# Graph network kernel: who adds to the node sums in the layer-2 attention passes

**Profiler page.** How to read it: one execution, slowest core, us unless ns; L and a number is a source line. 1 busy time by engine, 2 the same in 40 slices (tenths; PEclk the granted TensorE clock), 3 DMA queues, 4 the chain that set the end, 5 groups by cost and what they waited for, 6 DMA issues and landing times. The chain is left out here.

```text
span 5234.8 us, 60063 instructions
## 1 busy us (share of the span) xinstructions
PE 3869.6 (74%) x16731; PEld 2961.0 (57%) x16731; DVE 3456.7 (66%) x6698; ACT 1886.9 (36%) x3980; POOL 3016.7 (58%) x3023
## 2 busy tenths in 40 slices
PE   0666667776498788866788887988888699855653
PEld 0566356665244666653566666866666587444442
DVE  8998845555687666667699986658999743222224
ACT  0000622222386333325466663436666443200001
POOL 2676767776777777740467761127776321077772
PEclk9755866666698777778899998998999899977777
DMA  1233144444201544452677773137877511233334
GB/s 49 45 97 80 25 124 133 133 131 80 60 3 23 141 130 128 130 93 90 190 222 226 230 208 93 42 108 224 235 229 225 162 63 76 107 105 105 105 106 64
DMA packets 281736, 630.51 MB, mean 120 GB/s; under 512 B 71564, under 2 KB 126192, under 8 KB 278256
## 3 DMA queue, kind: packets, MB, share of 16 engines
q0 software_dynamic: 159168, 436.21, 32.7%
q1 hardware_dynamic: 122288, 190.89, 11.4%
HBM read 560.35 MB, written 65.91 MB: 120 GB/s over the span
## 5 line engine op out<-in xcount | busy, mean ns | idle before, releaser
L1020 PE MATMUL edge_sums<-edge_rows,edge_hot 128*128 128x272 f32 (+2 forms) x3712 | 1252.6, 503 | 592.7 <-issue 251.0
L1020 PEld LDWEIGHTS edge_sums<-edge_rows,edge_hot 128*128 128x128 f32 x3712 | 918.8, 255 | 852.9 <-issue 499.0
L953 POOL DMA_INDIRECT edge_rows<-kv_rows,dst_index x928 | 877.8, 946 | 634.3 <-issue 258.9
L1030 DVE TENSOR_TENSOR l_acc<-l_acc,edge_sums 128x272 f32 (+2 forms) x928 | 395.3, 426 | 446.3 <-PE edge_sums L1020 423.2
L953 POOL DMA_INDIRECT edge_rows<-rel_rows,dst_other_index x464 | 438.6, 945 | 234.2 <-issue 137.7
L953 POOL DMA_INDIRECT begun_rows<-xl_rows,dst_index x464 | 443.1, 955 | 190.2 <-issue 134.0
L953 POOL DMA_INDIRECT edge_rows<-rows,src_index x464 | 438.7, 946 | 162.9 <-issue 131.9
L208 POOL DMA_INDIRECT table_src<-src_src_stage_all x333 | 413.7, 1242 | 158.2 <-issue 100.0
L1284 PE MATMUL edge_own_rows<-dst_x,edge_hot_t 128*128 x1856 | 463.4, 395 | 32.1 <-ACT edge_hot_t L984 21.1
L1284 PEld LDWEIGHTS edge_own_rows<-dst_x,edge_hot_t 128*128 128x128 f32 x1856 | 353.8, 196 | 93.9 <-issue 36.3
L1030 DVE TENSOR_TENSOR last_acc<-last_acc,edge_sums 128x256 f32 x232 | 97.8, 421 | 431.3 <-PE edge_sums L1020 431.3
(11 more groups left out here) (454 smaller groups left out, 6932.2 us busy)
## 6 DMA issues: line engine op xcount, KB each, us to landing
edge_where<-local_dst SPq DMA_DIRECT2D x174, 256.0 KB, 3.9
dst_rank_keys<-in_dst SPq DMA_DIRECT2D x85, 312.5 KB, 3.4
rel_rows<-nodes_out SPq DMA_DIRECT2D x25, 1024.0 KB, 3.8
edge_where<-local_src SPq DMA_DIRECT2D x58, 256.0 KB, 3.5
edge_rows<-kv_rows,dst_index POOLq DMA_INDIRECT x928, 4.0
kv_rows<-nodes_out SPq DMA_DIRECT2D x50, 260.0 KB, 2.0
edge_rows<-rows,src_index POOLq DMA_INDIRECT x464, 2.8
begun_rows<-xl_rows,dst_index POOLq DMA_INDIRECT x464, 2.9
```

The lines of the kernel that those rows point to most:

```text
L953: pool.indirect_dma_start(out=self.rows[:, h * U + b, 0:self.width], out_offset=None, in_=self.source[:, :], in_offset=bass.IndirectOffset ...
L1020: last = nc.tensor.matmul(sums[p % len(sums)][:, 0:width], self.hot[s % 2][:, 2 * (p % 4) + i, :], self.half(s)[:, 2 * (p % 4) + i, first: ...
L1030: nc.vector.tensor_tensor(into, into, sums[p % len(sums)][:, 0:width], ALU.add).then_inc(stored, 1)
```

**Timings so far.**

| what | value |
|---|---|
| median of three runs | 5238.32 us (5222.76 to 5240.02) |
| the profiled execution, time and span | 5236.61 us, 5234.8 us |
| granted TensorE clock, mean of the span | 0.82 |
| busy: TensorE, VectorE, ScalarE | 3869.6, 3456.7, 1886.9 us |
| the additions in question | 0.4 us each, 128x272 f32 |
| fetch of queries for four tiles (L1284), start to end | 1.9 us |
| five small activations that form the rescale, start to end | 1.6 us (2907.58 to 2909.16 us) |

**Task.**

```python
q = (xn @ wq[l] + bq[l]).reshape(n, H, DH)      # H = 8, DH = 32
k = (xn @ wk[l] + bk[l]).reshape(n, H, DH)
v = (xn @ wv[l] + bv[l]).reshape(n, H, DH)
scores = jnp.einsum('ehd,ehd->eh', q[dst], k[src]) * scale
m = jax.ops.segment_max(scores, dst, num_segments=n)
ex = jnp.exp(scores - m[dst])
z = jax.ops.segment_sum(ex, dst, num_segments=n)
attn = ex / z[dst]
agg = jax.ops.segment_sum(attn[:, :, None] * v[src], dst, num_segments=n)
```

**Change tried.** In the two passes, VectorE no longer adds. For each pair TensorE adds a third product to the same PSUM bank, identity times the node sums so far, and ScalarE copies the bank over the node sums. The product of pair n+1 by one-hot matrices is issued ahead of the identity product of pair n within a group. ScalarE's list gets copies at four places; of a chunk's first half the four copies stand ahead of `mark_by_act` of its second half. The `dot` false path stays as it is.

```diff
@@ VectorE, step_dot
-                if chunk(d):
-                    tiles = e.node_tiles(nc, dve, 2 * d)
-                    add(8 * d + 2, tiles[2])
...
                     fix(c, tiles[0])
                     weigh(2 * c + 1, 0)
-                    dve.wait_ge(fixed, c + 1)
-                    add(8 * c, tiles[0])
                     weigh(2 * c + 1, 1)
-                    add(8 * c + 1, tiles[1])
@@ TensorE
+            def pairs_on_sums(s, numbers):
+                pe.wait_ge(copied, copies * (s + 1))
+                pe.wait_ge(e.hotted, s + 1)
...
+                def products(n):
+                    p = 4 * s + n
+                    pe.wait_ge(weighed, 2 * s + n // 2 + 1)
+                    after(pe, stored, p - len(sums) + 1)
+                    for i in range(2):
+                        nc.tensor.matmul(sums[p % len(sums)][:, 0:width], e.hot[s % 2][:, 2 * n + i, :],
+                                         e.half(s)[:, 2 * n + i, first:first + width], start=(i == 0), stop=False)
+
+                def sums_so_far(n):
+                    p = 4 * s + n
+                    after(pe, stored, p)
+                    if p % 8 == 0:
+                        pe.wait_ge(fixed, p // 8 + 1)
+                    nc.tensor.matmul(sums[p % len(sums)][:, 0:width], k.ident[:, :], flat_tile(acc, nodes[n]),
+                                     start=False, stop=True).then_inc(summed, 1)
+
+                for at, n in enumerate(numbers):
+                    products(n)
+                    if at:
+                        sums_so_far(numbers[at - 1])
+                sums_so_far(numbers[-1])
...
-                    pairs(2 * d + 1, (0, 1))
+                    pairs_on_sums(2 * d + 1, (0, 1))
...
-                    pairs(2 * d + 1, (2,))
+                    pairs_on_sums(2 * d + 1, (2,))
...
-                    pairs(2 * d + 1, (3,))
+                    pairs_on_sums(2 * d + 1, (3,))
...
-                    pairs(2 * c, (0, 1, 2, 3))
+                    pairs_on_sums(2 * c, (0, 1, 2, 3))
@@ ScalarE
+            def keep(s, numbers):
...
+                for n in numbers:
+                    p = 4 * s + n
+                    act.wait_ge(summed, p + 1)
+                    nc.scalar.activation(flat_tile(acc, nodes[n]), sums[p % len(sums)][:, 0:width], ACT.Copy).then_inc(stored, 1)
+
+            def step_dot(f):
+                c, d = f - 1, f - 2
+                if chunk(c):
+                    pick(c)
+                if chunk(d):
+                    keep(2 * d + 1, (0, 1))
+                if chunk(c):
+                    e.mark_by_act(nc, act, 2 * c, summed)
+                    form(c)
+                if chunk(d):
+                    keep(2 * d + 1, (2,))
+                e.spot(nc, act, 2 * f + 2, expanded)
+                if chunk(d):
+                    keep(2 * d + 1, (3,))
+                if chunk(c):
+                    act.wait_ge(lowered, c + 1)
+                    nc.scalar.activation(raised_t[:, :], raised_t[:, :], ACT.Exp).then_inc(raised, 1)
+                    place(c)
+                e.spot(nc, act, 2 * f + 3, expanded)
+                if chunk(c):
+                    keep(2 * c, (0, 1, 2, 3))
+                    e.mark_by_act(nc, act, 2 * c + 1, summed)
```

More of the change, by code:

```diff
@@ L1181, in step_dot @@
             def step_dot(f):
-                c, d = f - 1, f - 2
+                c = f - 1
                 if chunk(f):
                     multiply(4 * f)
-                if chunk(d):
-                    tiles = e.node_tiles(nc, dve, 2 * d)
-                    add(8 * d + 2, tiles[2])
                 if chunk(c):
                     runs(c)
-                if chunk(d):
-                    add(8 * d + 3, tiles[3])
                 if chunk(f):
@@ L1196, in step_dot @@
                     links(c)
-                if chunk(d):
-                    tiles = e.node_tiles(nc, dve, 2 * d + 1)
-                    add(8 * d + 4, tiles[0])
                 if chunk(f):
                     multiply(4 * f + 2)
-                if chunk(d):
-                    add(8 * d + 5, tiles[1])
                 if chunk(c):
                     lower(c)
-                if chunk(d):
-                    add(8 * d + 6, tiles[2])
                 if chunk(f):
                     multiply(4 * f + 3)
-                if chunk(d):
-                    add(8 * d + 7, tiles[3])
-                if chunk(f):
                     fold(2 * f + 1)
@@ L1327, in pairs @@
                     e.add_pair(nc, pe, 4 * s + n, sums, stored, summed, first, width)
+            held = {}
+            def pairs_on_sums(s, numbers):
+                pe.wait_ge(copied, copies * (s + 1))
+                pe.wait_ge(e.hotted, s + 1)
+                if s not in held:
+                    held[s] = e.node_tiles(nc, pe, s)
+                nodes = held[s]
+                def products(n):
[17 more added lines that the diff above has]
+                sums_so_far(numbers[-1])
             def step_dot(f):
@@ L1417, in form @@
                 nc.scalar.activation(shape[:, :], k.ident[0:8, 0:8], ACT.Copy, scale=drop[:, 1:2]).then_inc(shaped, 1)
+            held = {}
+            def keep(s, numbers):
+                if s not in held:
+                    held[s] = e.node_tiles(nc, act, s)
+                nodes = held[s]
+                for n in numbers:
[24 more added lines that the diff above has]
+                    e.mark_by_act(nc, act, 2 * c + 1, summed)
             e.spot(nc, act, 0, expanded)
             e.spot(nc, act, 1, expanded)
+            if dot:
+                for f in range(CHUNKS + 2):
+                    step_dot(f)
+                return
             for f in range(CHUNKS + 1):
@@ L1424, in _ @@
                     pick(c)
-                    if dot:
-                        e.mark_by_act(nc, act, 2 * c, summed)
                     form(c)
@@ L1432, in _ @@
                     place(c)
-                    if dot:
-                        e.mark_by_act(nc, act, 2 * c + 1, summed)
                 e.spot(nc, act, 2 * f + 3, expanded)
```

**Effect.** Slower: a run takes 9.7% more time than it did.

The kernel after the change takes 5735.09 us (median of 8 runs, 5733.48 to 5749.22), the kernel before, run beside it, 5237.03 us (8 runs, 5213.09 to 5240.04). The ratio is 1.0965, 95% interval 1.0947 to 1.0982: about 500 us slower.

What follows compares the result with a forecast made beforehand. It took VectorE to bound the pass before and a loop from chunk to chunk afterwards: terms summing to 27.5 us, 6.3 more than now, taken as 5.6 for overlap; 58 x 5.6 = 325 us, so 5560 us, 5450 to 5660 us.

Steps and rivals of the forecast that it cites:

- a loop of waits: In layer 2's two attention passes: the odd half's marks wait for copies that need the weighing, chunk to chunk, 27.5 us.
- the sum of the loop: Six terms of a chunk, from the end of marking to the odd half's marks: 27.5 us, 6.3 more than before.
- two odd pairs with their identity products and copies: First term, on TensorE and ScalarE from the end of marking: 4.2 us a chunk.
- VectorE bounds the pass: Before the change: VectorE busy 617 of 730 us sets the pace; eight additions, 3.4 us a chunk, leave it.
- By busy time all three engines fit in 21 us: After the change: the work of VectorE, ScalarE and TensorE would each fit in 21 us a chunk; the order would not.
- The rival, 5170 us if the marks were never waited for: In the passes: TensorE alone sets the pace, about 20 us a chunk with the products; near 5170 us; chance of faster 0.06.
- The copy was mis-sized: On ScalarE: each of eight copies of 272 columns takes about 0.5 us, estimated between 0.4 and 1.15.
- The marks land on the loop: On ScalarE: the odd half's marks, 3.6 us, must follow the copies of the even half's four sums.
- Some overlap that I have not counted may take a microsecond: Discount on the chunk's summed terms: 5.6 us more a chunk taken in place of 6.3.
- multiply and fold: Term on VectorE after the fetch: 3.4 us a chunk, read as 2913.88 to 2917.56 less one addition.
- marks of the even half, rescale, copy: Term on ScalarE after the odd pairs: 3.6 + 1.6 + 0.5 us a chunk.
- start of the weighing to the end of the fourth copy: Term after VectorE's fold: weighing, four pairs with their products, the last copy, 8.2 us a chunk.

**Why the prediction was wrong.**

It forecast slower, 5560 us within 5450 to 5660 us; 5735 us were measured, so the direction held and the size did not. The main cause of the loss was forecast and is shown: a loop of waits, once a chunk, between TensorE and ScalarE. (A chunk is eight pairs of edge tiles in two halves, even and odd, and a pass has 29 of them. The marks are the one-hot matrices that ScalarE makes for TensorE's products; the weighing is VectorE's work on the values that the products sum.) ScalarE now has the odd half's marks behind the copies of the even half's sums, and each identity product waits for the copy before it. With the marks put ahead of the copies and the product made to read a constant tile without a wait, and all added work left in, the kernel took 5330.7 us beside 5215.3 us of the kernel before, a ratio of 1.022 against 1.0965: about 390 of 503 us gone. The rest, about 113 us, comes with the eight identity products, as without them the ratio fell to 1.0001.

The step that failed is the sum of the loop, 27.5 us a chunk, and in it above all one term: two odd pairs with their identity products and copies, forecast at 4.2 us, took 6.1 us. 0.9 us more than forecast come with the second product's wait for the first copy (from the first product to the end of the second copy 4.4 us, against 3.6 us in the kernel without that wait), and 1.0 us is TensorE at half clock, which the forecast does not have in its sum.

Step by step:

- **VectorE bounds the pass: wrong.** It was read from a busy time of 617 in 730 us. A kernel that leaves the additions out altogether, on any engine, takes 5219.5 us beside 5215.6 us. The pace before is close to that of GpSimd, which starts a gather every 1.25 us, 16 a chunk, 20.0 of 21.4 us. It looked idle because 0.30 us of each gather is shown as "issue". So moving the additions could gain nothing. The forecast slower time did not rest on this step.
- **By busy time all three engines fit in 21 us: right as a sum, but no bound.** With the two waits taken away and the work left in, TensorE was busy 537 of 600 us, 20.6 us of a period of 23.0. The other 2.4 us are mostly waits for the weighing (1.3 us a chunk), for ScalarE's exponential (0.7) and "issue" (0.2).
- **The rival, 5170 us if the marks were never waited for: wrong.** That kernel, with the products' wait gone as well, took 5330.7 us.
- **The copy was mis-sized, to the harmless side:** 0.5 us estimated, 0.39 us measured.
- **The marks land on the loop: right.** Put ahead of the copies, they give back 3.55 points, 185 us, and the period falls from 29.9 to 27.05 us. Put late in the kernel before, they cost 118 us by themselves.
- **"Some overlap that I have not counted may take a microsecond": wrong.** No such overlap is in the terms, which follow each other without a gap. The discount of 0.7 us made the forecast 5.6 us a chunk where 8.5 was measured. Without it the forecast would have been about 5600 us, still too low: the larger part of the miss is the sum.
- **The sum of 27.5 us a chunk: too small.** The means over 27 chunks of the first pass stand in this table. The 3.4 us for multiply and fold were a slip as well: 2917.56 - 2913.88 less one addition of 0.43 is 3.25.

| term of the loop | forecast, us | measured, us | in chunks at full clock |
|---|---|---|---|
| end of the odd marks to the end of the second odd copy | 4.2 | 6.1 | 5.1 |
| marks of the even half, rescale, copy | 5.7 | 5.3 | 5.3 |
| identity product and fetch | 2.4 | 2.7 | 2.7 |
| multiply and fold | 3.4 | 3.5 | 3.5 |
| start of the weighing to the end of the fourth copy | 8.2 | 8.7 | 8.5 |
| marks of the odd half | 3.6 | 3.5 | 3.5 |
| sum | 27.5 | 29.8 | 28.6 |

The term that missed by most, in two neighbouring chunks of the kernel after. At full clock it runs from 2796.92 us, the end of the marks, to the end of the second copy at 2802.00, 5.1 us:

```profile
2795.77 1.15 ACT L1006 ACTIVATE edge_hot<-edge_hot,all_ones 128x1024 f32<-128x1024 f32 x1
...
2797.56 2.07 PE L1325 MATMUL edge_sums<-edge_rows,edge_hot 128*128 128x272 f32 x8 [2.84 <-ACT edge_hot L1006]
...
2800.22 0.40 ACT L1441 ACTIVATE l_acc<-edge_sums 128x272 f32 x1 [2.90 <-PE edge_sums L1333]
...
2801.60 0.40 ACT L1441 ACTIVATE l_acc<-edge_sums 128x272 f32 x1 [0.99 <-PE edge_sums L1333]
```

In the next chunk the same work takes 6.8 us (2825.50 to 2832.27), as the products of two pairs take 3.35 us in place of 2.07:

```profile
2824.35 1.15 ACT L1006 ACTIVATE edge_hot<-edge_hot,all_ones 128x1024 f32<-128x1024 f32 x1
...
2826.14 3.35 PE L1325 MATMUL edge_sums<-edge_rows,edge_hot 128*128 128x272 f32 x8 [2.84 <-ACT edge_hot L1006]
...
2830.49 0.40 ACT L1441 ACTIVATE l_acc<-edge_sums 128x272 f32 x1 [4.59 <-PE edge_sums L1333]
...
2831.87 0.40 ACT L1441 ACTIVATE l_acc<-edge_sums 128x272 f32 x1 [0.99 <-PE edge_sums L1333]
```

The windows view of that chunk, one microsecond each (the seventh number behind the window is the granted clock):

```profile
2825.00:2826.00 1.00, 0.00 (x0) 0.00 (x0) 1.00 (x1) 0.90 (x3) 0.78 (x1) 1.00 0.83 233
2826.00:2827.00 1.00, 0.86 (x3) 0.72 (x4) 1.00 (x1) 0.00 (x0) 0.70 (x2) 0.89 0.69 233
2827.00:2828.00 1.00, 1.00 (x4) 0.75 (x3) 0.03 (x1) 0.00 (x0) 0.70 (x2) 0.50 0.70 150
2828.00:2829.00 1.00, 1.00 (x4) 0.77 (x3) 0.00 (x0) 0.00 (x0) 0.66 (x1) 0.50 0.86 250
2829.00:2830.00 1.00, 1.00 (x4) 0.51 (x2) 0.00 (x0) 0.00 (x0) 0.00 (x0) 0.50 0.83 229
2830.00:2831.00 1.00, 0.36 (x1) 0.00 (x0) 0.00 (x0) 0.40 (x1) 0.00 (x0) 0.90 0.43 175
```

TensorE stands idle for 2.84 us, waiting for the marks, and takes up work at 2826.14; then the granted clock falls from 1.00 (2.4 GHz) to 0.50 (1.2 GHz), where it stands from 2827 to 2830 us. Behind the same wait of 2.84 us in the chunk before it stayed at 1.00. In three of the 27 chunks the fall comes behind the wait for the weighing instead, and that term takes 10.2 us. The Trainium skill, page "TensorE: Matmul & The Clock Gate", section "HAM oscillation — how this bites in real kernels", describes a kernel in which the wait before each burst of matmuls throttles the clock anew, every time. The rows agree in kind, though here it happens in 41 of 54 chunks and not in all.

The starts of the rescaling, once a chunk, and the granted clock between them give the two parts of each kernel's period (54 chunks, both passes; the last one of each pass is left out, as the work on the nodes falls into it):

| kernel | mean period, first pass, us | chunks at full clock, of 54 | their period, us |
|---|---|---|---|
| before | 21.4 | 14 | 19.9 to 20.9 |
| the change | 29.9 | 13 | 28.6 |
| marks ahead of the copies | 27.05 | 2 | 25.5 |
| products without their wait | 27.1 | 4 | 25.4 to 25.5 |
| both | 23.0 | 51 | 22.8 to 23.0, one 24.8 |
| both, no products | 21.1 | 20 | 20.0 to 21.5 |
| before, without additions | 21.1 | 5 | 19.9 to 20.3 |

So the clock is not the cause of the loss: at full clock a chunk takes 28.6 us against about 20.2 us, 8.4 us more, much as in the mean. The kernel before has such stretches in 40 of its 54 chunks. But the forecast names no half clock in its loop, while the period of 21.2 us that it compared the loop with had such stretches in it. And of the 6.9 us a chunk that came back when both waits were taken away, 5.7 us (28.6 to 22.9) are the waits themselves; the other 1.2 us are a clock that no longer falls.

**What to carry to other kernels.**

Before work is moved off an engine that looks full, leave that work out altogether and time the kernel: here the answer was 5219.5 against 5215.6 us, and no move of it could have gained. An engine whose gaps are mostly "issue" can be close to full at a low busy share: GpSimd was busy 402 of 599 us of the first pass before, and its 16 gathers took 20.0 of 21.4 us a chunk; count its operations and multiply by their spacing. A job moved to an engine with a fixed list holds back all that stands behind it there while it waits, so what other engines need must stand ahead of it. Before a term is read from one chunk, look at several: here the clock made the same term 5.1 us in one chunk and 6.8 us in the next.

**What the runs showed of the hardware that was not expected.**

- An indirect gather of 128 rows costs GpSimd 1.25 us from start to start, 0.95 us of it busy. The Trainium skill, page "DMA: Bandwidth & Descriptors", section "SWDGE vs HWDGE vs iDMA", says that the descriptors of a DMA issued from GpSimd are computed there by software; that fits a steady cost on GpSimd for each gather, but no run here shows what the 1.25 us consist of.
- In the kernel after, 0.13 us pass from the end of an identity product (3009.34 us, 0.72 us long) to the copy's start at 3010.19, and about as much from a copy's end to the next product. So a turn of product, copy (0.40 us) and back takes 1.4 us, about three times what either engine works in it: TensorE's share of the turn is 0.46 us when the products follow each other. Behind the weighing copies are also 1.4 us apart where the product waits for no copy; there it is TensorE's work on a pair, three products of 0.46 us.
- With both waits taken away the granted clock stayed at full in 51 of 54 chunks, though TensorE waited about 1.3 us for the weighing in each; with only one of them taken away it fell to half in 52 and in 50 of them, behind waits of 2.2 and 2.4 us.
